# A post-norm transformer layer with 4-bit weights on eight cores: two load queues at the start, earlier codes, an output projection interleaved over token halves, and last roots by ScalarE

### What is the reference?

```python
# x: (8, 256, 512); 32 heads of 16; hidden size M = 1792
x = layernorm(x + attention(x, Wq, bq, Wk, bk, Wv, bv, Wo, bo))       # causal, float32
Wg, Wu, Wd = (NF4_CODE[q].reshape(-1, 64) * absmax[:, None] for q, absmax in (gate, up, down))
g = einsum('bsh,mh->bsm', x, Wg)
u = einsum('bsh,mh->bsm', x, Wu)
ffn = einsum('bsm,hm->bsh', silu(g) * u, Wd)
x = layernorm(x + ffn)                                                # var + 1e-5 under the root
```

### What was edited?

- The start: x is loaded by one transfer on SyncE's queue instead of two, and the two parts of the first weights by ScalarE's queue instead of SyncE's. The first codes are issued ahead of the second weights instead of behind them, and the third codes ahead of the first scales.
- The counts of `FILLS` change: two ScalarE passes now stand ahead of the second evacuation of the projections, and of its 70 passes ScalarE has 33 instead of 36 left when the feed-forward tiles begin. One VectorE filler call, between the statistics and the inverse root of the second token half, is gone.
- The output projection no longer does all four feature blocks of tokens 0 and then all of tokens 1: it starts when two blocks are there and takes them in a mixed order.
- The last two roots, those of the second norm, are a square root on ScalarE and a reciprocal on VectorE in place of the power on GpSimd.

```diff
     def loads(self):
-        steps = [("codes", 0), ("codes", 1), ("scales", 0), ("codes", 2), ("scales", 1)]
-        steps += [("codes", u) for u in range(3, 7)]
+        steps = [("codes", 0), ("codes", 1), ("codes", 2), ("scales", 0), ("codes", 3), ("scales", 1)]
+        steps += [("codes", u) for u in range(4, 7)]
...
 FILLS = {
-    'sp': [1, 1, 0, 0, 7, 0, 0, 19],
-    'act': [0, 0, 0, 1, 0, 1, 0, 2, 0, 1, 0, 2, 0, 2, 0, 2, 4, 4, 0, 0, 0, 1, 0, 0, 0, 1, 0, 1, 0, 1, 0, 1, 0, 7, 3,
-         0, 0, 3, 4, 3, 4, 3, 4, 3, 4, 3, 4, 1, 0, 0],
-    'dve': [0, 0, 0, 0, 0, 0, 0, 0, 0, 0, 0, 0, 0, 0, 0, 0, 0, 1, 0, 0, 0, 1, 0, 0, 0, 0, 0, 0, 1, 0, 0, 2, 0, 0, 3,
-         0, 3, 1, 4, 1, 3, 2, 2, 3, 2, 1, 3, 2, 1, 3, 3, 0, 0],
+    'sp': [1, 1, 1, 1, 5, 0, 0, 19],
+    'act': [0, 2, 0, 1, 0, 1, 0, 2, 0, 2, 0, 2, 0, 1, 1, 2, 4, 4, 0, 0, 0, 1, 0, 0, 0, 1, 0, 1, 0, 1, 0, 1, 0, 0, 0, 8, 3,
+         0, 0, 3, 3, 3, 4, 3, 3, 3, 4, 3, 3, 1, 0, 0],
+    'dve': [0, 0, 0, 0, 0, 0, 0, 0, 0, 1, 0, 0, 0, 1, 0, 0, 0, 1, 0, 0, 0, 0, 0, 0, 0, 0, 0, 0, 2, 1, 0, 0, 0, 0, 2,
+         0, 3, 5, 1, 3, 3, 3, 1, 3, 2, 1, 3, 1, 2, 3, 0, 0],
 }
...
-            for half, ks in enumerate((slice(0, KT // 2), slice(KT // 2, KT))):
-                sp.dma_start(x_in[:, ks], x_t[half]).then_inc(x_loaded[half], 16)
-                sp.dma_start(wqk[:, 0, half], w_start[half]).then_inc(qk_loaded[half], 16)
+            sp.dma_start(x_in[:], x_t).then_inc(x_loaded, 16)
             for f in range(1, KT):
+                fill()
                 sp.dma_start(wqk[:, f], w_qk[f - 1]).then_inc(qk_loaded[f + 1], 16)
-                fill()
+            fill()
             sp.dma_start(wv[:], w_vo[0]).then_inc(wv_loaded, 16)
-            fill()
...
-            for n in range(2 * QT):
+            for n in range(QT):
                 root(n)
...
+            for w in range(2):
+                act.dma_start(wqk[:, 0, w], w_start[w]).then_inc(qk_loaded[w], 16)
             act.dma_start(bqk[:], b_qk).then_inc(bqk_loaded, 16)
...
             fill()
+            act.wait_ge(pool_set, 5)
+            nc.scalar.activation(spread[:, 0:1], eps[:], ACT.Sqrt)
+            for t in range(QT):
+                act.wait_ge(moments_done, QT + t + 1)
+                nc.scalar.activation(spread[:, 1 + t:2 + t], moments[:, QT + t, 1:2], ACT.Sqrt, bias=eps[:]).then_inc(spread_done, 1)
...
-                dve.wait_ge(rs_done, n + 1)
-
+                if n < QT:
+                    dve.wait_ge(rs_done, n + 1)
+                else:
+                    dve.wait_ge(spread_done, n - QT + 1)
+                    nc.vector.reciprocal(root, spread[:, 1 + n - QT:2 + n - QT]).then_inc(rs_done, 1)
+                    dve.wait_ge(rs_done, n + 1)
...
             measure(1)
-            fill()
             find_inverse(1)
...
             pe.wait_ge(wo_loaded, 16)
-            pe.wait_ge(at_done, KT - 1)
-            for t in range(QT):
-                for f in range(KT - 1):
-                    project_out(t, f)
-                pe.wait_ge(at_done, KT + t)
-                project_out(t, KT - 1)
+            pe.wait_ge(at_done, 2)
+            for t, f in ((0, 0), (0, 1), (1, 0), (0, 2), (0, 3), (1, 1), (1, 2), (1, 3)):
+                if f >= KT - 2:
+                    pe.wait_ge(at_done, f + 1 if f < KT - 1 else KT + t)
+                project_out(t, f)
```

More of the change, by code:

```diff
@@ L160 @@
 FILLS = {
-    'sp': [1, 1, 0, 0, 7, 0, 0, 19],
-    'act': [0, 0, 0, 1, 0, 1, 0, 2, 0, 1, 0, 2, 0, 2, 0, 2, 4, 4, 0, 0, 0, 1, 0, 0, 0, 1, 0, 1, 0, 1, 0, 1, 0, 7, 3,
-         0, 0, 3, 4, 3, 4, 3, 4, 3, 4, 3, 4, 1, 0, 0],
-    'dve': [0, 0, 0, 0, 0, 0, 0, 0, 0, 0, 0, 0, 0, 0, 0, 0, 0, 1, 0, 0, 0, 1, 0, 0, 0, 0, 0, 0, 1, 0, 0, 2, 0, 0, 3,
-         0, 3, 1, 4, 1, 3, 2, 2, 3, 2, 1, 3, 2, 1, 3, 3, 0, 0],
+    'sp': [1, 1, 1, 1, 5, 0, 0, 19],
+    'act': [0, 2, 0, 1, 0, 1, 0, 2, 0, 2, 0, 2, 0, 1, 1, 2, 4, 4, 0, 0, 0, 1, 0, 0, 0, 1, 0, 1, 0, 1, 0, 0, 0, 8, 3,
+         0, 0, 3, 3, 3, 4, 3, 3, 3, 4, 3, 3, 1, 0, 0],
+    'dve': [0, 0, 0, 0, 0, 0, 0, 0, 0, 1, 0, 0, 0, 1, 0, 0, 0, 1, 0, 0, 0, 0, 0, 0, 0, 0, 0, 0, 2, 1, 0, 0, 0, 0, 2,
+         0, 3, 5, 1, 3, 3, 3, 1, 3, 2, 1, 3, 1, 2, 3, 0, 0],
 }
@@ L214, in build @@
         rs = sb("rs", [P, 4, 2 * QT], F32)
+        eps = sb("eps", [P, 1], F32)
+        spread = sb("spread", [P, 1 + QT], F32)
         first = sb("w_first", [P, FRESH, TILE], F32)
@@ L243, in build @@
         ps_scores = [ps_pair, ps_s[0], ps_s[1]]
-        x_loaded = [sem(f"x_loaded{half}") for half in range(2)]
+        x_loaded = sem("x_loaded")
         qk_loaded = [sem(f"qk_loaded{n}") for n in range(KT + 1)]
@@ L269, in build @@
         added, stored = sem("added"), sem("stored")
+        spread_done = sem("spread_done")
         ps_out = [ps_s[1], ps_pair]
@@ L342, in _ @@
             nc.gpsimd.memset(power[:], -0.5).then_inc(pool_set, 1)
-            pool.wait_ge(pool_set, 4)
+            nc.gpsimd.memset(eps[:], EPS).then_inc(pool_set, 1)
+            pool.wait_ge(pool_set, 5)
             nc.gpsimd.affine_select(out=ident[:], in_=ident[:], compare_op=ALU.not_equal, fill=1.0, base=0,
@@ L605, in project @@
                     pe.wait_ge(qk_lo_done, n - 1)
+                if n == 0:
+                    pe.wait_ge(x_loaded, 16)
                 for k in range(KT):
-                    if n == 0 and k % (KT // 2) == 0:
-                        pe.wait_ge(x_loaded[k // (KT // 2)], 16)
                     done = nc.tensor.matmul(ps_x[n % 2][:, 0:L], wqk[:, f, w, k * P:(k + 1) * P], x_in[:, k],
@@ L839 @@
     for core in range(CORES):
-        own = {"x_t": x[core].reshape(L, 2, KT // 2, P).transpose(1, 3, 2, 0), "x_tok": x[core].reshape(QT, P, D).transpose(1, 0, 2)}
+        own = {"x_t": x[core].reshape(L, KT, P).transpose(2, 1, 0), "x_tok": x[core].reshape(QT, P, D).transpose(1, 0, 2)}
         in_maps.append({name: np.ascontiguousarray(a) for name, a in {**own, **shared}.items()})
```

### Where does the old version spend its time?

How to read it: one execution, slowest core, us unless ns; L and a number is a source line. 1 busy time by engine, 2 the same in 40 slices (tenths; PEclk the granted TensorE clock), 3 DMA queues, 4 the chain that set the end, 5 groups by cost and what they waited for, 6 DMA issues and landing times.

```text
span 164.2 us, 2575 instructions; the slowest of 8 cores (161.3 to 164.2 us)
## 1 busy us (share of the span) xinstructions
PE 150.0 (91%) x1020; PEld 113.9 (69%) x1020; DVE 114.6 (70%) x154; ACT 125.5 (76%) x123; POOL 10.9 (7%) x25
## 2 busy tenths in 40 slices
PE   7689899999999999979879899999999999998950
PEld 7377688875445665658679678877788777875640
DVE  6031777999899625896789996857749493984392
ACT  3035987999999699999595989999999999920000
POOL 5500000000000060000140000000000000000020
PEclk9999999999999999999999999999999999999997
DMA  7799979979105599995008499990423415000003
GB/s 134 220 289 311 307 181 330 335 219 305 61 6 70 164 275 297 292 325 191 1 0 329 172 352 278 292 305 4 192 42 150 129 63 172 19 2 4 0 0 128
DMA packets 6267, 28.51 MB, mean 174 GB/s; under 512 B 848, under 2 KB 880, under 8 KB 6000
## 3 DMA queue, kind: packets, MB, share of 16 engines
q1 hardware_dynamic: 6112, 28.35, 55.9%
q10 hardware_dynamic: 144, 0.00, 0.0%
HBM read 27.79 MB, written 0.52 MB: 172 GB/s over the span
## 4 chain that ended last, share of the span: by engine, by line
PE 57%; DVE 20%; DMA 7%; issue 7%; ACT 4%; POOL 2%; SPq 1%; POOLq 1%; DVEq 0%; ACTq 0%
PE ps_s L597 20%; DMA w_first<-q_codes 7%; PE ps_o L706 6%; PE ps_o L770 6%; PE ps_s L648 4%; ACT aside L119 3%; PE ps_s L652 3%; DVE red L506 3%; PE ps_o L626 3%; PE ps_x L610 3%; PE ps_o L775 2%; PE ps_x L775 2%; DVE aside L126 2%; DVE w_rest L130 2%; PE ps_x L597 2%
## 5 line engine op out<-in xcount | busy, mean ns | idle before, releaser
L119 ACT ACTIVATE aside<-aside 128x1536 f32<-128x1536 f32 x42 | 61.1, 1475 | 0.0
L597 PE MATMUL ps_s<-xt,w_rest 128*128 128x256 f32 x176 | 39.9, 379 | 0.6 <-DVE w_rest L135 0.6
L597 PEld LDWEIGHTS ps_s<-xt,w_rest 128*128 128x128 f32 x176 | 33.4, 190 | 6.4 <-issue 1.9
L130 DVE SCALAR_TENSOR_TENSOR w_rest<-w_rest,aside 128x1536 f32<-128x1536 f32 x11 | 19.3, 1756 | 1.3 <-DVE aside L126 0.5
L135 DVE SCALAR_TENSOR_TENSOR w_rest<-w_rest,scales 128x1536 f32<-128x1536 f32 x11 | 19.3, 1754 | 0.2
L126 DVE TENSOR_SCALAR aside<-aside 128x1536 f32<-128x1536 f32 x14 | 13.4, 955 | 7.3 <-ACT aside L119 7.3
L610 PE MATMUL ps_x<-x_in,wqk 128*128 128x256 f32 x64 | 15.6, 384 | 1.9 <-DMA wqk<-w_start 1.2
L119 ACT ACTIVATE w_rest<-w_rest 128x1536 f32<-128x1536 int32 x11 | 16.2, 1473 | 0.0
L119 ACT ACTIVATE aside<-w_rest 128x1536 f32<-128x1536 int32 x11 | 16.2, 1473 | 0.0
L506 DVE TENSOR_REDUCE red<-ps_s 128x6 f32<-128x768 f32 x16 | 14.5, 948 | 0.0
L610 PEld LDWEIGHTS ps_x<-x_in,wqk 128*128 128x128 f32 x64 | 11.4, 190 | 4.2 <-DMA wqk<-w_start 1.9
(11 more groups left out here) (89 smaller groups left out, 217.4 us busy)
## 6 DMA issues: line engine op xcount, KB each, us to landing
scales<-absmax SPq DMA_DIRECT2D x14, 768.0 KB, 5.9
w_rest<-q_codes SPq DMA_DIRECT2D x11, 768.0 KB, 10.1
w_first<-q_codes SPq DMA_DIRECT2D x3, 768.0 KB, 13.8
wqk<-w_qk SPq DMA_DIRECT2D x3, 512.0 KB, 11.8
wv<-w_vo SPq DMA_DIRECT2D x1, 1024.0 KB, 16.5
wo<-w_vo SPq DMA_DIRECT2D x1, 1024.0 KB, 8.8
x_in<-x_t SPq DMA_DIRECT2D x2, 256.0 KB, 4.3
wqk<-w_start SPq DMA_DIRECT2D x2, 256.0 KB, 5.3
```

The costliest lines, as they stand in the source:

```text
L119: self.nc.scalar.activation(to, source, ACT.Prelu, bias=bias, scale=scale, alpha=slope).then_inc(bent, 1)
L130: self.nc.vector.scalar_tensor_tensor(weights, weights, FLOOR, aside, ALU.max, ALU.subtract).then_inc(self.joined, 1)
L597: done = nc.tensor.matmul(out, left, right, start=n == 0, stop=n == len(parts) - 1)
```

### What were the times without the change?

| | us |
|---|---|
| median of 3 executions | 166.82 (165.43 to 170.48) |
| the profiled execution: its time | 166.1 |
| the profiled execution: span of the slowest core | 164.2 |
| spans of all cores | 161.3 to 164.2 |
| busy in the span: PE | 150.0 (91%) |
| busy: ACT (ScalarE) | 125.5 (76%) |
| busy: DVE (VectorE) | 114.6 (70%) |
| busy: POOL (GpSimd) | 10.9 (7%) |
| granted TensorE clock, all cores | 0.982 to 0.995 |

### What was expected?

TensorE was taken as the limit, with short waits for others. The terms 0.5 + 0.97 + 0.65 + 0.4 = 2.5 us off 166.82 gave 164.3 us; predicted 164.2 us, range 162.2 to 166.8.

### What happened to the run time?

Slower: a run takes 3.0% more time than it did.

The changed kernel is slower: a median of 171.25 us (170.74 to 182.56) against 166.31 us for the kernel before, over the three executions above and a fourth of 165.81 us. The ratio is 1.0305, with a 95% interval of 1.0222 to 1.0388. The profiled execution took 170.93 us; the spans of its cores are 165.7 to 168.9 us, against 161.3 to 164.2.

The account below looks back on a forecast made before the run.

Parts of the forecast that it names:

- Two queues bring x and both first weights together, which is about neutral.: Start of the kernel: the first projection starts later, the second without a gap, so the cost is about neutral.
- Earlier codes take away the 1.04 us ... so I count 0.5 us here.: Start: earlier codes end TensorE's 1.04 us idle; two passes ahead and later second weights leave 0.5 us gain.
- strongest other way: Start: codes hold up the projections, two passes the second evacuation, 3 us together, about 167.5 us; slower had chance 0.07.
- The middle, 0.97 us.: Second half's norm: a shorter GpSimd root without the VectorE pass beside it removes the 0.97 us wait for the transposition.
- The wait of 1.10 us ahead of the output projection: Middle: TensorE idles 1.10 us before the output projection and can fill that; tokens 1 end some 0.9 us sooner.
- The last tile's weights, 0.65 us: Feed-forward tiles: ScalarE enters three passes ahead, about 4.5 us, so the 0.65 us wait for the last tile's weights goes.
- the roots, 0.4 us: Last norm: ScalarE root and VectorE reciprocal take some 0.4 us less than GpSimd's 0.78 us, table load hidden.

### Why was the prediction wrong?

The prediction was 164.2 us (its sum gave 164.3), 1.6% faster than before. The kernel took 171.25 us against 166.31, and the ratio of the two is 1.0305 (1.0222 to 1.0388). The prediction gave 0.07 to a slower kernel.

The main cause of the slowdown is the move of the first weights to ScalarE's DMA queue, ahead of the 4 KB bias of queries and keys that stood alone there, beside a SyncE queue filled with large transfers. The bias landed at 12.9 us instead of 4.0 in the mean of the cores, and the first placement, the matmuls that sort the projected features for the scores, began 3.6 us later, on every core 1.1 us behind the bias. With these loads alone changed, the kernel before became 3.5 us slower (162.0 to 165.5 us, mean spans of the cores compared; the ratio of the slowest cores was 1.0199, 0.9916 to 1.0482). With them alone put back, the changed kernel became 2.7 us faster (167.4 to 164.8). The mechanism is that the two queues are served packet for packet. On one core of the changed kernel, from 3 to 7 us, SyncE's queue moved 167 packets with 0.80 MB, and ScalarE's 175 packets with 0.33 MB. When SyncE issued nothing behind x until x had landed, the bias landed at 7.3 us, and placement began 2.7 us sooner than in the changed kernel. With the bias issued ahead of the first weights it landed at 5.3 us, but its 144 packets held up the weights, and placement began 2.1 us later still.

- **"Two queues bring x and both first weights together, which is about neutral."** This is the step that failed. The prediction put the cost of the two queues at nothing. It spoke of x and the first weights as if nothing else were moved then, and did not ask what SyncE would issue while ScalarE's queue was being served. It did not speak of the bias, although ScalarE needs it for every copy of a projection out of PSUM and it had moved from the first place to the third in its queue. With the new first loads alone, placement began 3.4 us later, where the prediction had the cost near zero.
- **"Earlier codes take away the 1.04 us ... so I count 0.5 us here."** Wrong in sign. That wait went; but it had stood on three of eight cores only (1.04, 0.62 and 0.47 us), and on seven cores another of 0.9 us came, for the copy behind the second evacuation, since two passes of 1.49 us stand ahead of it. With the first loads put back, the third projection also waited up to 2.1 us for the second weights, which now stand behind the codes, and the kernel was still 2.8 us slower than before. About 1.9 us of that had come by the value projection, the rest behind it. The prediction had this as its strongest other way, at 3 us and 167.5 us. Its mechanism came, at about two thirds of that size, but the prediction weighed it on top of a start held to be neutral, and so even this way ended below what was measured.
- **The middle, 0.97 us.** The mechanism came as told: the root took 0.55 us instead of 2.02, and on core 0 the output projection of tokens 1 ended 1.0 us sooner after the value projection (0.9 was expected) and the second half's transposition began 1.4 us sooner after the value projection. But nothing of it reached the end. The VectorE pass of 1.76 us that no longer stood beside the root now stood ahead of the first hidden tile, where VectorE had five passes in a row instead of four, and TensorE's wait there grew from 0.55 to 1.55 us. From the value projection to the first down projection it is 53.1 us instead of 52.1. With two of those five passes moved behind the tile it was 51.3 us, and the wait was gone. The wait of 1.10 us ahead of the output projection, besides, was that of the slowest core: three others (1, 5 and 7) had 0.66 to 0.75 us, and four (2, 3, 4 and 6) show none.
- **The last tile's weights, 0.65 us, and the roots, 0.4 us.** Right in direction. The wait was to go and fell to 0.3 us. With the changes of the two norms alone it stayed at 0.65 us, so its fall comes with the counts; whether by ScalarE's three passes, as predicted, or by VectorE's new counts was not separated. The roots brought 0.36 us. Together 0.6 us were won, of 1.05.

In the middle, the one-column root on GpSimd took 2.02 us beside a VectorE pass of 1.76 us, and 0.55 us without it. The Trainium skill, in "SBUF — State Buffer", section "Who interferes with whom", names a shared port pair of VectorE and GpSimd that one of them locks for itself; the trace agrees with it.

### What carries over to other kernels?

A second DMA queue is no private road: where the other queue was full, it got one packet for each of the other's (167 to 175), so its rows of 2 KB lost to rows of 4 to 6 KB. A small tensor of many tiny packets did harm both behind and ahead of the weights there; alone on its queue it landed at 4.0 us. Ask of every moved load what the other queues will hold in those microseconds, and which small operands an engine needs before it can take its first result out. And when a pass is taken from beside a short wait, look where it goes: moved ahead of the next product that TensorE needs, the pass of 1.76 us used up the whole gain of the shorter root and the mixed order.

### What did the runs show of the hardware?

A slow pace of TensorE after a wait was not expected. On core 3 of the changed kernel it had been idle for 3.38 us; then 16 matmuls of 256 columns took 547 ns each in the mean and up to 792, where the median of the same line is 379. The weight loads slowed too, to a median of 328 ns instead of 190. The next lines are the group of these matmuls from 8 to 13.9 us (its mean time in ns stands behind the busy time), and then PE's busy time, granted clock, DMA share and GB/s in three stretches:

```profile
L621 PE MATMUL ps_x<-x_in,wqk 128*128 128x256 f32 x16 | 5.9, 547 | 3.4 <-DMA wqk<-w_start 3.4
```

```profile
4.60:8.00 3.40, 0.05 (x1) 1.00 0.92 219
8.00:11.80 3.80, 3.77 (x9) 1.00 0.89 268
11.80:13.90 2.10, 2.10 (x9) 1.00 0.97 273
```

At the usual pace eight of these matmuls take 1.99 us, as on core 0 and in the kernel before (its second projection on core 0); in the second stretch nine take 3.77 us. The granted clock is 1.00 throughout, which is the upper of its two levels, 2.4 GHz. So that column does not show this slowing. On other cores of the changed kernel eight matmuls took 3.60 us behind a wait of 0.87 us, and 1.99 us behind one of 1.06 us: the wait alone does not decide it. With the bias ahead of the weights, where the waits were 4.3 to 6.1 us, all eight cores were slow: 6.2 to 6.8 us for sixteen matmuls. Where the slow pace comes from stays open; no row here shows it.

The end of the first loads also differs from core to core in one execution, by 2.5 us in the changed kernel (first projection at 5.52 to 8.03 us). The eight cores run one program, and later stretches agree within 0.9 us. The slowest core of this execution is the one whose first loads came last.
